# Mixture-of-experts blocks moved from a stage of their own into the attention stage

### What is the reference?

```
xn = layernorm(x)                                   # x [1, 4096, 256]
q, k, v = heads(xn @ c_attn_w + c_attn_b)           # 16 heads of width 16
p = softmax(causal(q @ k.T / 4))                    # heads 0, 1, 2: region weights 1.6, renormalised
a = (p @ v) @ c_proj_w + c_proj_b
w, e = top_k(softmax(xn @ router_w.T), 2); w /= sum(w)
# each choice k fills 8 experts of capacity 1280 in token order
y[slot] = gelu(xn[slot] @ w1[e]) @ w2[e]            # w1 [8, 256, 1024], w2 [8, 1024, 256]
out = x + a + sum over k of w[k] * y[slot of (token, k)]
```

### What does the change do?

The expert stage is gone. The blocks of experts are cut into units (x: the transpose; h: half of the first layer, twice; y: the second layer), and units into chunks, which TensorE does between the score, product and maximum matmuls: 7 blocks beside the first tiles of maxima and 4 beside each of the 16 heads. The PSUM ring of maxima has two banks in place of four, the other two hold units. VectorE empties each unit, and scales the second layer's by the token's gate; ScalarE applies the GELU in SBUF, four blocks together once a head. The weights of a block (w1 and w2, 1 MB each) are fetched from DRAM for every block into two buffers. GpSimd adds a block's rows to an array in DRAM that begins as x plus the bias, with a scattering store that adds; the lists carry the gate beside the token, and slots unused go to rows past the end.

```diff
-MAX_RING = 4
+MAX_RING = 2
+X_RING = 2
...
+SLOTS = 4
+FIRST_BLOCKS = 7
+UNITS = 4
+PART = KF // 2
+HEAD_BLOCKS = 4
...
+def first_units():
+    order = [("x", 0, 0), *hidden_units(0)]
+    for b in range(1, FIRST_BLOCKS):
+        order += [("x", b, 0), *hidden_units(b), ("y", b - 1, 0)]
+    return order + [("y", FIRST_BLOCKS - 1, 0)]
+def head_units():
+    ahead = [unit for b in range(HEAD_BLOCKS - 1) for unit in (("x", b, 0), *hidden_units(b))] + [("x", HEAD_BLOCKS - 1, 0)]
+    together = [*hidden_units(HEAD_BLOCKS - 1), ("y", 0, 0)]
+    return ahead, together, [("y", b, 0) for b in range(1, HEAD_BLOCKS)]
+def chunks_of(units):
+    return [(unit, c) for unit in units for c in range(unit_chunks(unit))]
...
+def spread_head(together_at, end):
+    ahead, together, behind = (chunks_of(units) for units in head_units())
+    at = {(u, n): [] for u in range(NQ) for n in range(4)}
+    for k, chunk in enumerate(ahead):
+        at[divmod(k * (4 * together_at + 2) // len(ahead), 4)].append(chunk)
+    at[together_at, 2] += together
+    for k, chunk in enumerate(behind):
+        at[divmod(4 * together_at + 4 + k * 4 * (end - together_at - 1) // len(behind), 4)].append(chunk)
+    return at
+FIRST_ORDER = first_units()
+HEAD_ORDER = sum(head_units(), [])
+FIRST_BESIDE = spread_first(len(FIRST_TILES), FIRST_START)
+GELU_AT, GELU_AT_LAST = 18, 5
+HEAD_BESIDE, LAST_BESIDE = spread_head(GELU_AT, NQ), spread_head(GELU_AT_LAST, 13)
...
-        w1_sb = sb("w1_sb", [P, KD, E, F], scope=weights)
-        w2_sb = sb("w2_sb", [P, E, KF, D], scope=weights)
-
-
-        lent = w2_sb[:].rearrange("p e k d -> p (e k d)")
-        xT_all = lent[:, E * F // 2 * KD:].rearrange("p (c x) -> p c x", c=NCH)
+        front = ctx.enter_context(ExitStack())
+        lent = sb("lent", [P, 2 * NCH * CH * KD], scope=front)
...
+                    sp.dma_start(side_dram[0:S, :], x_rows).then_inc(side_begun, 16)
+                    sp.dma_start(side_dram[S:S + P, :], x_rows[0:P, :]).then_inc(side_begun, 16)
+                    sp.dma_start(xn_dram[S:S + P, :], x_rows[0:P, :]).then_inc(side_begun, 16)
...
+                    wait_apart(pool, "pool", side_begun, START + 48)
+                    for n in range(BIAS_PARTS):
+                        rows = slice(n * (S // BIAS_PARTS), (n + 1) * (S // BIAS_PARTS))
+                        pool.dma_start(side_dram[rows, :], b_proj.to_broadcast([S // BIAS_PARTS, D]),
+                                       accum_op=ALU.add).then_inc(bias_added, 16)
...
-        def stage_experts():
...
+        def stage_attend(num, rden, den_last, side_late, weights, hidden, o_stored, o_summed, raw_loaded):
...
+                psX = scope.enter_context(nc.psum_tensor("psX", [P, X_RING, CH], F32))
+                part = KD * F
+                w1_now = [weights[:, q * part:(q + 1) * part].rearrange("p (k f) -> p k f", k=KD) for q in (0, 1)]
+                w2_now = [weights[:, q * part:(q + 1) * part].rearrange("p (k d) -> p k d", k=KF) for q in (2, 3)]
...
+                    def load_w1(h, b, free):
+                        expert = sp.value_load(expert_of[0:1, bass.ds(block_of(h, b), 1)], min_val=0, max_val=E - 1)
+                        if free is not None:
+                            wait_apart(sp, "sp", xu_ready, START + free + 1)
+                        q = buffer_of(h, b)
+                        sp.dma_start(w1_now[q], w1_dram[bass.ds(expert, 1)].rearrange("e p k f -> (e p) k f")).then_inc(w1_here[q], 16)
...
+                        if kind == "h" and part == KF // PART - 1:
+                            load_w1(*to, unit_at(h, unit))
+                        if kind == "y":
+                            load_w2(*to, unit_at(h, unit))
...
-                    def side_sum(n):
...
+                    def gather(h, b, idx, turned):
+                        if turned is not None:
+                            wait_apart(pool, "pool", xu_ready, START + turned + 1)
+                        slot = b % SLOTS
+                        pool.indirect_dma_start(out=xg[slot][:], out_offset=None, in_=xn_dram,
+                                                in_offset=bass.IndirectOffsetOnAxis(ap=idx, axis=0),
+                                                bounds_check=S + P - 1, oob_is_err=False).then_inc(gathered[slot], 16)
+                    def add_rows(h, b, idx):
+                        q = buffer_of(h, b)
+                        wait_apart(pool, "pool", xu_done, START + unit_at(h, ("y", b, 0)) + 1)
+                        if not (h is None and b == 0):
+                            wait_apart(pool, "pool", added[1 - q], 16 * (used_twice(h, b + 1)))
+                        pool.indirect_dma_start(out=side_dram, out_offset=bass.IndirectOffsetOnAxis(ap=idx, axis=0),
+                                                in_=y_now[q][:], in_offset=None, bounds_check=S + P - 1, oob_is_err=False,
+                                                compute_op=ALU.add).then_inc(added[q], 16)
...
+                    def take_unit(h, unit):
+                        kind, b, part = unit
+                        q, at = buffer_of(h, b), psX[:, bank_of(h, unit), :]
+                        dve.wait_ge(xu_ready, START + unit_at(h, unit) + 1)
+                        if kind == "x":
+                            ins = dve.tensor_copy(xgT[q][:], at[:, 0:D].rearrange("p (k t) -> p k t", k=KD))
+                        if kind == "h":
+                            ins = dve.tensor_copy(hidden[:, b % SLOTS, PART * part:PART * part + PART, :], at.rearrange("p (k t) -> p k t", k=PART))
+                        if kind == "y":
+                            if not (h is None and b < 2):
+                                dve.wait_ge(added[q], 16 * used_twice(h, b))
+                            if h is not None:
+                                dve.wait_ge(rows_ready, START + ROWS * h + 2)
+                            gate = gate_of[:, b:b + 1] if h is None else gate_now[:, b:b + 1]
+                            ins = dve.tensor_scalar(y_now[q][:], at[:, 0:D], gate, None, ALU.mult)
+                        ins.then_inc(xu_done, 1)
...
+                                for unit in units_over(beside(h)[u, n]):
+                                    take_unit(h, unit)
...
+                    def gelu(h, b):
+                        act.wait_ge(xu_done, START + unit_at(h, ("h", b, KF // PART - 1)) + 1)
+                        act.activation(hidden[:, b % SLOTS, :, :], hidden[:, b % SLOTS, :, :], ACT.Gelu).then_inc(gelu_done, 1)
+                    for b in range(FIRST_BLOCKS):
+                        gelu(None, b)
...
+                            if u == (GELU_AT_LAST if is_last(h) else GELU_AT):
+                                for b in range(HEAD_BLOCKS):
+                                    gelu(h, b)
...
+                    def chunk(h, unit, c):
+                        kind, b, part = unit
+                        n, q, twice, at = unit_at(h, unit), buffer_of(h, b), used_twice(h, b), psX[:, bank_of(h, unit), :]
+                        if c == 0 and not (h is None and n < X_RING):
+                            pe.wait_ge(xu_done, START + n + 1 - X_RING)
+                        if kind == "x":
+                            pe.wait_ge(gathered[b % SLOTS], 16 * gathers_of(h, b))
+                            if h is None and b == 0:
+                                pe.wait_ge(tokens_ready, START + 2)
+                            for k in range(KD):
+                                ins = pe.transpose(at[:, k * P:(k + 1) * P], xg[b % SLOTS][:, k * P:(k + 1) * P], ident)
+                        if kind == "h":
+                            f = PART * part + c
+                            if f == 0:
+                                pe.wait_ge(xu_done, START + unit_at(h, ("x", b, 0)) + 1)
+                                pe.wait_ge(w1_here[q], START + 16 * twice + 16)
+                            for k in range(KD):
+                                ins = pe.matmul(at[:, c * P:(c + 1) * P], w1_now[q][:, k, f * P:(f + 1) * P], xgT[q][:, k, :],
+                                                start=(k == 0), stop=(k == KD - 1))
+                        if kind == "y":
+                            if c == 0:
+                                pe.wait_ge(gelu_done, START + block_of(h, b) + 1)
+                                pe.wait_ge(w2_here[q], START + 16 * twice + 16)
+                            ins = pe.matmul(at[:, 0:D], hidden[:, b % SLOTS, c, :], w2_now[q][:, c, :], start=(c == 0), stop=(c == KF - 1))
+                        if c == unit_chunks(unit) - 1:
+                            ins.then_inc(xu_ready, 1)
...
+                                for unit, c in beside(h)[u, n]:
+                                    chunk(h, unit, c)
...
+                            sp.wait_ge(xu_ready, START + UNITS * NB)
+                        if u == 22:
+                            for q in (0, 1):
```

(127 more changed lines are left out.)

283 lines of the change are left out of this document (73 added, 210 removed).

### What did one profiled run look like?

One profiled execution on the slowest core, in us unless ns is written; L12 is line 12 of the kernel. 1 busy time (PEld: TensorE's weight loads), 2 busy tenths in 40 slices (PEclk: granted clock), 3 DMA queues, 4 the chain that ended last, 5 costly groups with the idle time before them and its releaser, 6 DMA issues. The chain is left out here.

```text
span 2374.0 us, 54252 instructions
## 1 busy us (share of the span) xinstructions
PE 2097.7 (88%) x15763; PEld 1096.1 (46%) x15764; DVE 1557.3 (66%) x2893; ACT 1323.2 (56%) x2547; POOL 571.2 (24%) x746
## 2 busy tenths in 40 slices
PE   6574999999993999989989999889899999999985
PEld 5224999999993233333333333333333333333324
DVE  7521222222220998988988989889889898898703
ACT  1241111111110077877877878778778778787880
POOL 1372222222223001130220321311312213114121
PEclk9787999999996589999999999999999999999998
DMA  9593111111111002222221221222211212212244
GB/s 327 106 134 63 36 35 35 38 38 35 35 35 41 28 17 60 53 64 63 46 71 51 60 69 42 70 59 54 64 63 45 68 58 57 66 44 71 49 161 118
DMA packets 106228, 156.24 MB, mean 66 GB/s; under 512 B 20600, under 2 KB 60086, under 8 KB 105734
## 3 DMA queue, kind: packets, MB, share of 16 engines
q1 hardware_dynamic: 82758, 113.47, 16.4%
q0 software_dynamic: 18656, 35.31, 7.5%
q10 hardware_dynamic: 4576, 4.47, 0.5%
HBM read 92.70 MB, written 73.34 MB: 70 GB/s over the span
## 5 line engine op out<-in xcount | busy, mean ns | idle before, releaser
L1129 DVE TENSOR_REDUCE mxp<-psM 128x1 f32<-128x512 f32 (+2 forms) x2304 | 1311.0, 638 | 187.5 <-PE psM L1242 106.1
L1205 ACT ACTIVATE probs<-psS 128x512 f32<-128x512 f32 (+1 forms) x2192 | 1119.1, 598 | 375.9 <-PE psS L1275 351.1
L1275 PE MATMUL psS<-qa,ka 50*128 50x512 f16 (+3 forms) x2304 | 684.2, 373 | 83.6 <-ACT probs L1205 58.2
L1255 PE MATMUL psM<-ka,qa 48*128 48x512 f16 (+2 forms) x2304 | 681.8, 380 | 72.9 <-DMA ka<-qk_scratch 36.3
L1297 PE MATMUL psO<-probs,vh 128*32 128x512 f32 (+2 forms) x5056 | 594.3, 550 | 0.7 <-ACT probs L1205 0.7
L1275 PEld LDWEIGHTS psS<-qa,ka 50*128 50x128 f16 x2304 | 175.1, 94 | 539.4 <-ACT probs L1205 474.4
L1255 PEld LDWEIGHTS psM<-ka,qa 48*128 48x128 f16 x2304 | 190.5, 94 | 334.8 <-DVE mxp L1129 251.2
L823 PEld LDWEIGHTS psH<-xgT,w_now 128*128 128x128 f32 x2272 | 266.6, 193 | 3.6
L823 PE MATMUL psH<-xgT,w_now 128*128 128x128 f32 x2272 | 266.9, 276 | 0.0
L760 DVE COPY xgT<-psX 128x256 f32<-128x256 f32 x71 | 30.2, 425 | 351.1 <-PE psX L811 351.1
L1108 POOL COPY vh<-v_all 128x544 f32 x14 | 9.4, 669 | 800.5 <-PE psO L1297 800.5
(11 more groups left out here) (142 smaller groups left out, 1194.4 us busy)
## 6 DMA issues: line engine op xcount, KB each, us to landing
o_scratch<-oT SPq DMA_DIRECT2D x128, 256.0 KB, 3.9
w_sb<-w SPq DMA_DIRECT2D x16, 1024.0 KB, 9.7
o_scratch<-o_scratch POOLq DMA_DIRECT2D x45, 256.0 KB, 4.1
y_scratch<-wv SPq DMA_DIRECT2D x71, 128.0 KB, 1.7
qa<-qk_scratch SPq DMA_DIRECT2D x116, 64.0 KB
ka<-qk_scratch SPq DMA_DIRECT2D x116, 64.0 KB
w_sb<-x SPq DMA_DIRECT2D x8, 512.0 KB, 6.1
xn_scratch<-w_sb ACTq DMA_DIRECT2D x8, 512.0 KB, 7.2
```

What stands on the lines that cost most here:

```text
L1129: dve.tensor_reduce(mxp[:, i, c:c + 1], psM[:, slot, 0:tile_width(tile)], AX, ALU.max).then_inc(m_done, 1)
L1205: act.activation(probs[u % 2][:, m, 0:w], psS[:, n % RING, 0:w], ACT.Exp).then_inc(exp_done, 1)
L1255: ins = pe.matmul(psM[:, slot, 0:w], qa[jg][rows, i * P:(i + 1) * P], ka[jg][rows, c * CH:c * CH + w], start=True, stop=not diagonal, tile ...
L1275: ins = pe.matmul(out_at[:, col:col + w], ka[j][rows, kb * P:(kb + 1) * P], qa[j][rows, (qt + 1) * CH - w:(qt + 1) * CH], start=True, stop ...
```

### What were the times without the change?

| what | value |
|---|---|
| measured time, median of 3 (lowest, highest) | 2375.91 us (2373.83, 2380.59) |
| the profiled execution: own time, span | 2375.79 us, 2374.0 us |
| busy TensorE, VectorE, ScalarE, GpSimd | 2097.7, 1557.3, 1323.2, 571.2 us |
| busy in 1100 to 1400 us (300 us): TensorE, VectorE, ScalarE | 274.83, 264.11, 233.03 us |
| mean of an xgT copy, a GELU, a y copy in the expert stage | 425, about 1020, 372 ns |
| DMA moved, mean rate | 156.24 MB, 66 GB/s |
| a load of 1 MB of weights, issue to landing | 9.7 us |

### What was predicted before the run?

VectorE was taken to bound a head before, TensorE at about 94 us after, with imperfect overlap. 2375.9 - 522 (expert stage) + 314 (16 heads, 19.6 us each) + 25 (opening) = 2193 us; predicted 2190 us, 8 in 10 between 2090 and 2290 us.

### What happened to the run time?

The edit cost 25.9% of the run time.

| | before | after |
|---|---|---|
| median of 4 runs | 2378.25 us | 2990.88 us |
| lowest, highest | 2373.83, 2386.04 us | 2978.76, 3020.94 us |
| ratio | | 1.259, 95% interval 1.2485 to 1.2696 |
| profiled execution: own time, span | 2375.79, 2374.0 us | 3020.94, 3019.2 us |

The kernel is 613 us slower. The execution that was profiled is the longest of the four, 1% over the median.

A forecast was written before the change was run, and what follows sets the result against it.

The forecast's parts named there:

- The expert stage leaves the path: Ahead of the attention stage: the experts' own stage, from 211.9 to 733.98 us, disappears, saving 522 us.
- near even: Outside heads and opening: list work, the side array and the tail together change the time by almost nothing.
- TensorE has room: In each head: TensorE's 92% busy is overlapping entries, really 65 us; four blocks add 29 us, making about 94 us.
- Two banks cost about 0.5 us in most quads: In the heads: VectorE holds at most 1.3 us of work while TensorE is away nearly 2 us, losing about 0.5 us.
- The burst around the GELUs: Once a head: hidden and output chunks around the GELUs starve VectorE and ScalarE; no separate size given.
- The opening gains 25 us: Start of the attention stage: seven blocks, VectorE almost full and 14 MB of weights to fetch lengthen it about 25 us.
- The strongest way to slower: Expert matmuls interrupt overlapping pairs, two banks lock engines: 127 us a head, 35 us opening, about 2430 us; slower 0.06.

### Why was the prediction wrong?

2190 us were forecast, between 2090 and 2290 us, and 2990.88 us were measured: the kernel became slower, not faster. The main cause is that a head grew by 61.9 us, from 93.4 to 155.3 us, sixteen times over, where 19.6 us were forecast. That is about 990 us, and the opening of the attention stage grew by 108 us, against 453 us saved ahead of that stage. Two things make up the growth of a head, and runs that change one of them at a time show them. The ring of maxima cut from four PSUM banks to two, in the kernel before and with nothing else, made a head 120.8 us long (2808.78 us in all, ratio 1.1838, 1.1805 to 1.1871). The four expert blocks added 34.5 us at two banks, and 33.8 us at three, where a head took 99.9 us without them and 133.7 us with them (one run each). The blocks cost TensorE's time: it was occupied for 37.3 us more a head at two banks and 37.1 us more at three.

Point by point:

- **The expert stage leaves the path, 522 us.** The stage did go, but the attention stage began at 280.9 us and not at 211.9 us. The prediction called the side array (x plus the bias, to which the experts' rows are added) near even. It was not: the eight transfers that add the bias into it land up to 68 us after they are issued, and the token stage does not end before them, so VectorE stood idle for 68.95 us. With the bias left out, that idle time was 0.33 us and the attention stage began at 208.4 us. The Trainium skill (DMA: Bandwidth & Descriptors, "Anatomy of one DMA — SWDGE (gpsimd) path") has a fit of 2.0 us plus bytes over 436,000 a microsecond for such transfers; by it the eight of 512 KB would be an estimated 12 us if they share the fixed part, and 26 us if each pays it in turn. The trace does not agree for these adds with rows of 1 KB: 68 us, and the measurement decides.
- **TensorE has room: 65 us of real array time in a head, so four blocks would bring it to 94 us.** This is the step that failed most. It took overlapping entries for empty array time. Counted from one matmul's start to the next, and at most its own length, TensorE was occupied for 85.8 us of the 93.4 us before, just as the profile's 92% said: 34.8 us for products, 40.6 us for scores and maxima, 10.0 us for the matmuls that add the causal mask, which the prediction does not name, and 0.4 us besides. A matmul that nothing follows closely counts in full here, so some room may hide in this, but it is far from 28 us. In the kernel after TensorE was occupied for 136.5 us: 40.6 us for the expert entries, where 29 us were forecast, and 10 us more for the old ones. The old ones grow by 13 us with two banks and no experts beside the heads, so the blocks are not shown to lengthen them. There was hardly a gap for the blocks to fill, and 34.5 us came on top. With three banks the same holds: occupied for 87.5 us of a head without the blocks, 124.6 us with them, and then busy for 94% of the time while VectorE was busy for 70%. With the expert matmuls replaced by small 16-bit ones in the same places, which left 15.0 of their 40.6 us, a head took 141.1 us, 14.2 us less, although the granted clock was 0.88 to 0.90 in place of 0.96.
- **Two banks cost about 0.5 us in most quads** (a quad is four key blocks against 512 queries, with four tiles of maxima beside it). The mechanism was right, the size was not. The kernel before with two banks takes 3.20 us in place of 2.39 us for a quad (medians), 0.8 us more, and 27.4 us a head in place of some 18 us. The prediction gave VectorE up to 1.3 us of work to live on while TensorE does products. In the quad that was followed it had 0.74 us left when they began, and it then stood idle for 0.72 us. The reason is that TensorE, which works in the order of its stream, stands before a quad's third and fourth tile until a reduction ends, and the products stand behind those tiles. Such waits of the maximum matmuls and their weight loads come to 1092.1 us in place of 284.7 us.
- **The burst around the GELUs starves the others once a head.** It did: from its first score matmul to the next quad's, that quad takes 10.95 us, against a median of 3.20 us with two banks and no experts. ScalarE's timeline in the kernel after (start us, us, idle before):

```profile
1493.44 1.28 ACT L1245 ACT_TABLE_LOAD   x1
1494.74 2.95 ACT L1245 ACTIVATE hidden<-hidden 128x1024 f32<-128x1024 f32 x3
1500.53 1.06 ACT L1245 ACTIVATE hidden<-hidden 128x1024 f32<-128x1024 f32 x1 [2.85 <-DVE hidden L1156]
1501.61 1.28 ACT L1256 ACT_TABLE_LOAD   x1
```

  It is away from the scores for 9.5 us: four GELUs, two table loads, and 2.85 us for TensorE's eight chunks in one go. The Trainium skill (ScalarE: Activation LUTs, "What ACT_TABLE_LOAD costs") gives about 1283 ns for a load of any set; the trace agrees, with 1283 ns for each of the 17 ahead of GELUs and the 17 ahead of exponentials.
- **The opening gains 25 us.** It lost 108 us. From the stage's first VectorE instruction to the first score it took 208 us in place of 100 us in the profiled executions, and 181 to 189 us in four other kernels with the same seven blocks. The ring is a small part of it: with two banks in the kernel before it took 117 us. The prediction named VectorE as the full engine and set no price on TensorE at a lower clock. The stretch ran at a granted clock of 0.60, so for most of it at the lower of the two levels (1.2 and 2.4 GHz). The clock stood at 0.50 from 240 to 360 us, and TensorE did nothing in the first 41 us of that and 0.48 us of work in the next 34 us. Here are the stretches of the kernel after (from and to, length, then busy us and instructions of TensorE, its weight loads, VectorE, ScalarE and GpSimd, then clock, DMA share and GB/s):

```profile
240.00:281.00 41.00, 0.00 (x0) 0.00 (x0) 0.15 (x2) 0.17 (x1) 20.76 (x28) 0.50 0.01 1
281.00:315.00 34.00, 0.48 (x2) 0.31 (x2) 0.59 (x3) 1.12 (x1) 20.34 (x12) 0.50 0.25 75
315.00:360.00 45.00, 41.15 (x141) 22.63 (x141) 22.78 (x40) 2.11 (x2) 1.00 (x1) 0.50 0.40 118
...
281.00:489.00 208.00, 166.84 (x532) 87.06 (x532) 92.72 (x158) 9.80 (x9) 32.92 (x21) 0.60 0.36 110
```

  The kernel before had 0.50 in its opening too, but there VectorE was busy for 66 us of the 68 us up to the first score, and a slow TensorE still kept up. Now VectorE waits for TensorE before a tile (its timeline in the opening; here a tile every 1.69 us):

```profile
378.85 0.69 DVE L1145 TENSOR_REDUCE mxp<-psM 128x1 f32<-128x512 f32 x1 [0.99 <-PE psM L1340]
380.54 0.69 DVE L1145 TENSOR_REDUCE mxp<-psM 128x1 f32<-128x512 f32 x1 [0.99 <-PE psM L1340]
```

  With the expert matmuls replaced by small 16-bit ones the opening still took 165 us, at a clock of 0.50. Kernels that do the same work there went faster where the clock was higher: 208 us at 0.60, 189 us at 0.67 with the chunks of the heads put together, 183 us at 0.71 with the bias left out, and 181 us at 0.76 with three banks. How the 108 us divide between TensorE's added work and its clock was not tested.
- **The strongest way to slower** named the lock-step of two banks and priced it at 127 us a head and 2430 us. It had the direction and most of the mechanism with a chance of 0.06, which was far too little: the profile before already showed all three engines between 78% and 92% busy (233.03 to 274.83 us of the 300 us from 1100 to 1400 us).

### What carries over to other kernels?

Work moved beside a stage is free only in the idle time of the engine that does it, counted from the start of one instruction to the start of the next. Here TensorE had 7.6 us of it a head and was given 40.6 us, 29 us by the forecast. A buffer ring between two balanced engines must last for the stretch in which its filler does something else: here a head took 93.4 us with four banks, 99.9 us with three and 120.8 us with two. So price the ring alone, with a one-line run of the old kernel, before anything is built on it. In this kernel the end of a stage waits for all its transfers, so a slow one belongs where nothing stands behind it.

### What did the runs show of the hardware?

Eight adding transfers of 512 KB, with rows of 1 KB and a broadcast row as the source, landed 14.8 to 68 us after they were issued; which of the three makes them slow was not tested. With the expert matmuls made smaller (one run) the granted clock of the heads was 0.88 to 0.90 in place of 0.96, with TensorE busy for 88% of the time in both, so a lighter load was not simply a faster one. And the experts' fp32 matmuls and transposes, set between 16-bit pairs, occupy TensorE for 40.6 us a head from start to start, but for 32.7 us when put together by units. The 16-bit matmuls around them were not longer for it: at three banks they occupied 84.5 us with the blocks beside them and 87.5 us without.
